# Row lists as byte offsets, and a lent column in every 6th group in place of every 8th

## The chip, the cores and the metric

The kernel runs on one core of a Trainium2 chip. The metric is the device time of one execution in microseconds (us); runs of the same kernel are compared by their median. The engines of the core are TensorE (PE), VectorE (DVE), ScalarE (ACT), GpSimd (POOL) and SyncE (SP); SP, ACT and POOL can issue DMAs.

## What is computed

Four graph layers over 12,500 nodes of 64 numbers and 200,000 edges sorted by target (dst), each followed by a layer norm of the sum with its input. Every layer needs the row x[src] of each edge:

```python
msg = x[src] * edge_weight[:, None]                 # layer 0
agg = jax.ops.segment_sum(msg, dst, num_segments=n)
...
msg = jax.nn.relu(x[src] + edge_attr)               # layer 1
agg = jax.ops.segment_sum(msg, dst, num_segments=x.shape[0])
...
x_i = node_features[dst]; x_j = node_features[src]  # layer 2
msg = jnp.concatenate([x_i, x_j - x_i], axis=-1) @ W.T + b
h = jax.ops.segment_sum(msg, dst, num_segments=node_features.shape[0])
...
h = x @ Wr                                          # layer 3: 8 attention relations
s = h @ a_src; d = h @ a_dst
e = jax.nn.leaky_relu(s[src] + d[dst], negative_slope=NEG_SLOPE)
...
x = _layernorm(x + layer(x), axis=-1)               # after each layer
```

## The kernel before

**Tiling.** The edges are cut into G = 196 groups of GE = 1024 edges: 128 partitions (P) by S = 8 columns. For layers 0, 1 and 2 there is one pass each over the 196 groups (`pass0`, `pass1`, `pass2` of each engine); a fourth stage serves layer 3. For every group POOL gathers the rows of its sources into the buffer `got` (a view of `gat`), which has Q = 4 slots: one indirect DMA (L823) per column, 128 rows of 256 bytes each, at the indices in `idx`. In pass 0 VectorE weights the rows, in pass 1 VectorE adds the edge attributes `ea` and ScalarE takes the relu (L977), in pass 2 the rows go to TensorE as they are. TensorE sums them by target with one-hot matrices, VectorE adds the sums into `sum_t`. Dense work on blocks of 896 nodes lies between groups of the same pass. A pass over a new table begins when the last block of the one before is stored.

**Lent columns.** In some groups POOL gathers only 7 columns; the eighth is "lent" to SP (list `LENT[0]`) or to ScalarE (`LENT[1]`). That engine fetches the 128 rows itself. In `lent_rows` it takes, in each of the SPREAD groups ahead of the lent one, a share of the column: one register load (L348) of as many source numbers from its list `side_i`, and then for each row one DMA of 256 bytes (L352) from the table to the buffer `side` at the row that the register names. `side` has two halves, which the lent groups use in turn. When the group's turn comes, `lent_column` waits until the slot is free and the 128 rows are there (L358 to L360), and copies the column from `side` to `got` with one DMA (L361). Before, SPREAD is 8: SP lends in groups 13, 21, ... 189 and ScalarE in 17, 25, ... 193, 23 groups each, and each step holds 16 rows. The row lists are the sources as they are; the register's number is multiplied by the row length at each row DMA.

**SP's step of a group** (`pass_io`): it waits until the gathers of group t-4 have landed and issues the load of the indices of group t (L611); in pass 1 it then waits until the slot of t-4 is free (it is freed by ScalarE behind its relu, L979) and issues the load of `ea` (L614); now and then a block's load (L622) or store (L626); then `lent_column` and `lent_rows`. POOL needs the indices of group t when it begins that group. **ScalarE's step** is `lent_column`, its own work for the group (`take`), and `lent_rows`, for the list position two groups ahead. Every queue is worked through in program order, written out group by group.

VectorE's stream has small preparations between the first groups of pass 0 (`keys` behind group 4, and others), and counts them on the semaphore `s_prep`, which SP's `store_keys` waits for in its step 12.

Of the kernel before, what the change touches and what calls it, by code (L numbers as in the profile page):

```python
# [4 lines left out]
N, E, D, R = 12500, 200000, 64, 8  # L5
# [4 lines left out]
Q = 4  # L10
# [30 lines left out]
LAST = READY + (NB - 1) * CH + CH + 3  # L41
SPREAD = 8
LENT = [range(SPREAD + Q + 1, G, SPREAD), range(SPREAD + Q + 5, G, SPREAD)]

# [6 lines left out]
def program(nc, x, src_p, src_l0, src_l1, dst_p, type_p, weight_p, dst_f, type_f, dst_c, dst_w, type_w, edge_attr, weights, out):  # L51
# [10 lines left out]
    with ExitStack() as ctx:  # L62
# [277 lines left out]
        def lent_rows(eng, w, n, t):  # L340

            for k, to in enumerate(LENT[w]):
                if not to - SPREAD <= t < to:
                    continue
                if n == 0 and k == 0 and t == to - SPREAD:
                    eng.wait_ge(s_load[1], 48)
                lo, hi = [4 * (P // 4 * (t - to + SPREAD + j) // SPREAD) for j in range(2)]
                _, row_of = nc.values_load_multi_w_load_instructions(  # L348
                    side_i[w][k:k + 1, lo:hi], engines=[eng.engine], min_val=0, max_val=N - 1,
                    skip_runtime_bounds_check_because="a source is the number of a node")  # L350
                for p, v in zip(range(lo, hi), row_of):
                    eng.dma_start(side[w][p:p + 1, k % 2, :], X[n][bass.ds(v, 1), :]).then_inc(s_side[w][k % 2], 16)  # L352

# [76 lines left out]

        X = [x, x1_d, x2_d, x2_d, x3_d, x3_d]
        Y = {0: x1_d, 1: x2_d, 3: x3_d, 5: out}
        NI = NB // 2
# [5 lines left out]
        def _(sp):  # L439
# [23 lines left out]
            def store_keys():  # L463
                sp.wait_ge(s_prep, 4)
                sp.dma_start(sdw[D:2 * D, 2 * R:4 * R], sdw[0:D, 0:2 * R]).then_inc(s_patch, 16)
                sp.dma_start(key_d[:, 0:G, :].rearrange(flat), src_i).then_inc(s_keyst, 16)
                sp.dma_start(dst16_d[0:EP].rearrange("(p t) -> p t", p=P), dst16).then_inc(s_keyst, 16)
# [1165 lines left out]
        def _(dve):  # L1633
# [45 lines left out]
            for table in range(3):  # L1679
# [7 lines left out]
                if table == 0:  # L1687
# [24 lines left out]
                               p_tr[0:D, 0, 0:2 * R].rearrange("d (r c) -> d c r", c=2)))  # L1712

            def keys():
                dve.wait_ge(s_load[3], 48)
# [160 lines left out]
            def pass0(it, c):  # L1876
# [22 lines left out]
                if isinstance(it, int) and it == 0:  # L1899
                    for at, take in ((4, keys), (6, falls_of_rows), (8, order_of_edges)):  # L1900
                        if c == at:
                            take()
# [686 lines left out]
```

## Time and profile before

| | us |
|---|---|
| median of 3 runs (8151.58 to 8158.55) | 8158.08 |
| the profiled execution: its own time | 8139.84 |
| the profiled execution: its span | 8137.8 |
| pass 0, from POOL's first gather to that of pass 1 | 11.0 to 1948.5 |
| pass 1 | 1948.5 to 3889.8 |
| pass 2 | 3889.8 to 5954.4 |
| fourth stage | 5954.4 to 8137.8 |

A page of the profile gives the busy time of each engine over the whole span; the stages have different limits, so the stretches of the three passes are read apart. Register, semaphore and DMA-issuing instructions are not counted as busy, so SP has no busy share at all and ScalarE's does not hold its row DMAs: how full these two queues are is read from the start times of their instructions and from what they wait for.

### The profile page before, as it was taken

To read this page: it belongs to the slowest core of one execution; us is meant where nothing else is said; L and a number is where in the kernel's file an instruction comes from. 1 tells how busy PE (TensorE), PEld (TensorE's weight loads), DVE (VectorE), ACT (ScalarE), POOL (GpSimd) and SP (SyncE) were. 2 spreads that over 40 slices of the span, in tenths; PEclk is the share of its full clock that TensorE was granted. 3 is DMA by queue.
4 is the path that set the end of the run, shared out by engine and by line. 5 is a ranking of instruction groups with operands and counts; after the bars stand their busy time and mean duration, and the time that the engine had idled before them with its cause. 6 is when DMAs were issued, how large, how long until landed. Compare 5 with 4: busy or idle time off the path is not lost. (4 is left out here: it accounts for less than half of the span.)

```text
span 8137.8 us, 113182 instructions
## 1 busy us (share of the span) xinstructions
PE 3608.0 (44%) x14426; PEld 2864.0 (35%) x14427; DVE 3087.4 (38%) x5799; ACT 992.0 (12%) x3180; POOL 5875.2 (72%) x6168
## 2 busy tenths in 40 slices
PE   3444343443444444444343444443623555555555
PEld 3333333333222222222222222222312454555555
DVE  3323232323223232323222222222444666666666
ACT  0000000000000000000000000000211233333333
POOL 7777777776777777777677777777357777777771
PEclk6555655555565566565666656666655666666657
DMA  2111111111222222222111111111344455555553
GB/s 60 33 33 33 33 33 33 33 33 41 58 60 60 60 60 60 60 59 54 28 30 32 31 31 31 32 30 32 109 145 108 125 143 134 143 136 140 141 138 95
DMA packets 626606, 554.60 MB, mean 68 GB/s; under 512 B 397662, under 2 KB 397708, under 8 KB 625841
## 3 DMA queue, kind: packets, MB, share of 16 engines
q0 software_dynamic: 196288, 207.81, 12.7%
q1 hardware_dynamic: 373568, 276.30, 12.1%
q10 hardware_dynamic: 55984, 63.18, 2.7%
q14 instruction: 638, 5.22, 0.2%
q8 instruction: 128, 2.10, 0.1%
HBM read 440.63 MB, written 100.74 MB: 67 GB/s over the span
## 5 line engine op out<-in xcount | busy, mean ns | idle before, releaser
L823 POOL DMA_INDIRECT gat<-x_d,idx x3044 | 2889.0, 949 | 983.6 <-issue 928.3
L823 POOL DMA_INDIRECT gat<-rel_d,idx x1568 | 1516.0, 967 | 639.8 <-issue 477.6
L823 POOL DMA_INDIRECT gat<-in_x,idx x1522 | 1444.5, 949 | 472.4 <-issue 464.0
L1341 PE MATMUL p_all<-oh,gat 128*128 128x256 f32 x1568 | 713.6, 634 | 1135.2 <-DMA gat<-x_d,idx 1115.0
L1341 PE MATMUL p_all<-oh,msg 128*128 128x256 f32 x1568 | 719.1, 638 | 1116.8 <-DVE oh L1757 701.3
L1327 PE MATMUL p_all<-oh,msg 128*66 128x128 f32 x3136 | 704.9, 418 | 1122.1 <-DVE oh L1757 1122.1
L1757 DVE SCALAR_TENSOR_TENSOR oh<-dstf,fine_col,p_b 128x512 f32<-128x512 f32 x1578 | 1105.0, 741 | 108.6 <-DVE sum_t L1856 92.4
L1327 PEld LDWEIGHTS p_all<-oh,msg 128*66 128x66 f32 x3136 | 639.6, 231 | 1184.4 <-DVE msg L1883 1164.1
L1341 PEld LDWEIGHTS p_all<-oh,gat 128*128 128x128 f32 x1568 | 482.4, 322 | 1363.0 <-DMA gat<-x_d,idx 1260.9
L1341 PEld LDWEIGHTS p_all<-oh,msg 128*128 128x128 f32 x1568 | 487.9, 326 | 1339.6 <-ACT msg L977 1233.9
L1856 DVE TENSOR_TENSOR sum_t<-sum_t,p_all 64x128 f32 x784 | 222.4, 284 | 1374.1 <-PE p_all L1341 1204.5
L1477 PE MATMUL p_b<-oh,msg 128*72 128x128 f32 x3136 | 653.9, 395 | 64.3 <-ACT msg L1084 35.8
L1934 DVE TENSOR_TENSOR ea<-ea,gat 128x512 f32<-128x512 f32 x196 | 137.4, 701 | 1317.4 <-issue 1022.4
L1477 PEld LDWEIGHTS p_b<-oh,msg 128*72 128x72 f32 x3136 | 591.8, 222 | 82.5 <-ACT msg L1084 60.9
L1466 PE MATMUL p_all<-trip_s,oht 128*128 x1616 | 138.9, 236 | 983.0 <-DVE oht L2105 982.6
L1882 DVE COPY msg<-edge_w 128x8 f32<-128x8 f32 x196 | 37.9, 193 | 1297.7 <-DMA gat<-in_x,idx 1090.5
L1466 PEld LDWEIGHTS p_all<-trip_s,oht 128*128 128x128 bf16 x1616 | 116.9, 166 | 1032.2 <-issue 1030.8
L1084 ACT ACTIVATE msg<-ea,edge_w 128x64 f32<-128x64 f32 x1568 | 392.7, 333 | 0.3
L977 ACT ACTIVATE msg<-ea 128x512 f32<-128x512 f32 x196 | 123.3, 629 | 1775.0 <-DVE ea L1934 1637.5
L2105 DVE TENSOR_SCALAR oht<-drow,half_col 128x1024 bf16<-128x1024 int16 x202 | 100.1, 496 | 466.3 <-ACT trip L1069 323.7
L990 ACT ACTIVATE work<-p_all 65x896 f32<-65x896 f32 x14 | 12.8, 914 | 1903.7 <-PE p_all L1257 1503.8
L1069 ACT ACTIVATE trip<-gat 128x8 f32<-128x8 f32 x196 | 41.9, 214 | 1139.9 <-DMA gat<-rel_d,idx 1109.6
(276 smaller groups left out, 3477.0 us busy)
## 6 DMA issues: line engine op xcount, KB each, us to landing
trip<-x_d SPq DMA_DIRECT2D x5888, 0.2 KB
trip<-x_d ACTq DMA_DIRECT2D x5888, 0.2 KB
he_d<-gat ACTq DMA_DIRECT2D x196, 288.0 KB
ea<-he_d SPq DMA_DIRECT2D x196, 288.0 KB
ea<-in_edge_attr SPq DMA_DIRECT2D x196, 256.0 KB
drow<-dst_d SPq DMA_DIRECT2D x196, 256.0 KB, 3.5
gat<-x_d,idx POOLq DMA_INDIRECT x3044
trip<-in_x ACTq DMA_DIRECT2D x2944, 0.2 KB
```

What stands on the lines that cost most here:

```text
L823: nc.gpsimd.indirect_dma_start(out=gat[:, q, s, :] if width == HROW else got[:, q, s, :], out_offset=None, in_=table, in_offset=bass.Indir ...
L977: nc.scalar.activation(msg_d[:, c % 2, :, :], ea[:, c % Q, :, :], ACT.Relu).then_inc(s_msg, 1)
L1069: nc.scalar.activation(score[0:P, bass.ds(t + 1, 1), 0, :].rearrange("p a s -> p (a s)"), gat[:, q, :, D], ACT.Copy).then_inc(s_scan_copy, 1)
L1084: ins = nc.scalar.activation(msg[:, u, s, 0:D], hre[:, u, s, 0:D], ACT.Identity, scale=edge_w[:, bass.ds(a, 1), s])
L1327: ins = nc.tensor.matmul(p_sum[0:width, c % 2, 0:W], lhs(s), oh[:, c % 2, s, :], start=(s == 0), stop=(s == S - 1))
L1341: ins = nc.tensor.matmul(p_sum[:, c % 2, 0:2 * W], rows_of(s), oh[:, c % 2, s:s + 2, :].rearrange("p s w -> p (s w)"), start=(s == 0), sto ...
L1466: ins = nc.tensor.matmul(p_sum[:, 0, s * 6 * R:(s + 1) * 6 * R], oht_tile[:, :, s], table, start=True, stop=True)
L1477: ins = nc.tensor.matmul(p_b[0:HROW, 0, 0:W], msg[:, u, s, :], oh[:, u, s, :], start=(s == 0), stop=(s == S - 1))
L1757: return vec.scalar_tensor_tensor(out=oh[:, u, cut, :], in0=bc(dst.unsqueeze(2), P, S // 2, W), scalar=fine_col[0:P, bass.ds(at, 1)], in1= ...
L1856: ins = vec.tensor_tensor(part, part, p_sum[half(k), (c - 1) % 2, k * W:(k + 1) * W], ALU.add)
L1934: vec.tensor_tensor(ea[:, q, :, :], ea[:, q, :, :], got[:, q, :, :], ALU.add).then_inc(s_pre, 1)
L2105: vec.tensor_scalar(oht[:, :], drow[:, u, :], half_col[:, bass.ds(w, 1)], None, ALU.is_equal).then_inc(s_oh[3][0], 1)
```

## The change

SPREAD becomes 6, and the lent groups become 17, 23, ... 191 for SP and 20, 26, ... 194 for ScalarE: 30 each, 60 in all in place of 46. A column's 128 rows are cut into steps of 20, 20, 24, 20, 20 and 24 rows. VectorE multiplies both lists once by 256, the bytes of a row, behind group 2 of pass 0 (`row_bytes`), and counts `s_prep` one further; SP and ScalarE wait for that count before their first list load, and `store_keys` waits for 5 in place of 4. The row DMA takes the table as a flat array of bytes and the register as the offset in it.

```diff
-SPREAD = 8
-LENT = [range(SPREAD + Q + 1, G, SPREAD), range(SPREAD + Q + 5, G, SPREAD)]
+SPREAD = 6
+LENT = [range(SPREAD + Q + 7, G, SPREAD), range(SPREAD + Q + 10, G, SPREAD)]
...
                 if n == 0 and k == 0 and t == to - SPREAD:
-                    eng.wait_ge(s_load[1], 48)
+                    eng.wait_ge(s_prep, 5)
                 lo, hi = [4 * (P // 4 * (t - to + SPREAD + j) // SPREAD) for j in range(2)]
-                _, row_of = nc.values_load_multi_w_load_instructions(
-                    side_i[w][k:k + 1, lo:hi], engines=[eng.engine], min_val=0, max_val=N - 1,
-                    skip_runtime_bounds_check_because="a source is the number of a node")
-                for p, v in zip(range(lo, hi), row_of):
-                    eng.dma_start(side[w][p:p + 1, k % 2, :], X[n][bass.ds(v, 1), :]).then_inc(s_side[w][k % 2], 16)
+                _, at = nc.values_load_multi_w_load_instructions(
+                    side_i[w][k:k + 1, lo:hi], engines=[eng.engine], min_val=0, max_val=4 * D * (N - 1),
+                    skip_runtime_bounds_check_because="a source is the number of a node, here in bytes of its row")
+                for p, v in zip(range(lo, hi), at):
+                    eng.dma_start(side[w][p:p + 1, k % 2, :].bitcast(u8), X_bytes[n][bass.ds(v, 4 * D)].unsqueeze(0))\
+                        .then_inc(s_side[w][k % 2], 16)
...
+        u8 = mybir.dt.uint8
+        X_bytes = [t.rearrange("n d -> (n d)").bitcast(u8) for t in X[0:3]]
...
             def store_keys():
-                sp.wait_ge(s_prep, 4)
+                sp.wait_ge(s_prep, 5)
...
+            def row_bytes():
+                dve.wait_ge(s_load[1], 48)
+                for w in range(2):
+                    ch.add(vec.tensor_single_scalar(side_i[w], side_i[w], 4 * D, op=ALU.mult))
+                ch.wait()
+                dve.sem_inc(s_prep, 1)
...
-                    for at, take in ((4, keys), (6, falls_of_rows), (8, order_of_edges)):
+                    for at, take in ((3, row_bytes), (4, keys), (6, falls_of_rows), (8, order_of_edges)):
```

SP's queue in pass 1, at a step that holds a lent column, before (`ISA` at L352 is the multiplication of the register, `trip` is the buffer that holds the lists and `side`):

```order
L611 DMA idx<-in_src_p 128x8 [waits s_gat1]
L614 DMA ea<-in_edge_attr 128x512 [waits s_free1]
L360 ISA [waits s_side0_1,s_free1]
L361 DMA gat<-trip 128x64
L348 TENSOR_LOAD trip
L352 ISA
L352 DMA trip<-x_d 1x64
```

The last two rows stand 16 times in every step of before. The same place after the change, with the step behind it:

```order
L614 DMA idx<-in_src_p 128x8 [waits s_gat3]
L617 DMA ea<-in_edge_attr 128x512 [waits s_free3]
L361 ISA [waits s_side0_1,s_free3]
L362 DMA gat<-trip 128x64
L348 TENSOR_LOAD trip
L352 DMA trip<-x_d 1x256 x20
```

The order of the kinds is the same; the multiplication is gone from each row, and one register load is followed by 20 or 24 rows in place of 16.

VectorE's queue in pass 0 between groups 2 and 3, after the change (the rows at L1720 are new, the others stand as before):

```order
L1767 SCALAR_TENSOR_TENSOR oh<-dstf,fine_col,p_b 128x512 x2
L1857 ISA [waits s_msg,s_agg0]
L1857 TENSOR_TENSOR sum_t<-sum_t,p_all 66x128
L1720 TENSOR_SCALAR trip<-trip 30x128 [waits s_load1,s_vch]
L1720 TENSOR_SCALAR trip<-trip 30x128
L1892 COPY msg<-edge_w 128x8 [waits s_vch,s_gat0]
```

Both multiplications stand ahead of the instruction that waits for the gathers of group 3.

## Rows read from the trace of the kernel before

**Rows 1.** Page, costliest groups: busy, mean ns of one, idle before, releaser.

```profile
L1882 DVE COPY msg<-edge_w 128x8 f32<-128x8 f32 x196 | 37.9, 193 | 1297.7 <-DMA gat<-in_x,idx 1090.5
```

**Rows 2.** Passes 0, 1, 2: length; busy PE, PEld, DVE, ACT, POOL; clock, DMA share, GB/s.

```profile
11.00:1920.00 1909.00, 782.05 (x3617) 716.24 (x3617) 597.54 (x1306) 38.41 (x55) 1444.52 (x1522) 0.60 0.16 34
1948.00:3864.00 1916.00, 815.60 (x1937) 542.86 (x1937) 583.55 (x1091) 141.74 (x235) 1450.72 (x1522) 0.60 0.25 59
3889.00:5793.00 1904.00, 777.55 (x1755) 512.43 (x1755) 435.96 (x861) 11.88 (x13) 1438.33 (x1522) 0.62 0.15 31
```

**Rows 3.** Waits of POOL over the whole span: us in total, times, longest.

```profile
POOL gat L823 <- issue: 1869.9, 6130, 0.3
POOL gat L823 <- SPq L638: 55.3, 2, 29.0
```

**Rows 4.** Waits of SP's queue, pass 1, 2300 to 3600, and its issues there.

```profile
SPq L614 <- ACTq L979: 70.8, 74, 2.2
SPq L359 <- DMA trip<-x_d: 7.2, 12, 0.9
SPq L611 <- DMA gat<-x_d,idx: 6.1, 18, 0.8
...
trip<-x_d SPq DMA_DIRECT2D x2141, 0.2 KB
ea<-in_edge_attr SPq DMA_DIRECT2D x133, 256.0 KB
```

**Rows 5.** Order of time on SP, pass 1: start, us, line, DMAs in a row.

```profile
2990.59 6.50 SPq L352 DMA_DIRECT2D trip<-x_d  x16
2997.14 0.36 SPq L611 DMA_DIRECT2D idx<-in_src_p  x1
...
3006.44 0.36 SPq L611 DMA_DIRECT2D idx<-in_src_p  x1
...
3070.16 6.88 SPq L352 DMA_DIRECT2D trip<-x_d  x16
```

**Rows 6.** SP's instructions of line L352, 2300 to 3600: ns min/median/max.

```profile
L352 SPq MOVE trip<-x_d x2141: 29/29/38, 2300.3 to 3599.9; - x195
L352 SPq DMA_DIRECT2D trip<-x_d x2141: 224/228/308, 2300.4 to 3600.0; - x195
L352 SPq FUSED_REGOPS  x2140: 37/37/42, 2300.7 to 3599.8; - x195
```

**Rows 7.** Register loads: 16 words on SP, one word on SP and VectorE.

```profile
L348 SPq TENSOR_LOAD <-trip x133: 1137/1188/1997, 2307.6 to 3592.7; - x133
...
L386 SPq TENSOR_LOAD <-falls_i x1: 451/451/451, 8134.2 to 8134.2; - x1
...
L376 DVEq TENSOR_LOAD <-first_i x789: 297/304/1045, 34.4 to 8082.9; - x198
```

**Rows 8.** SP's lent column, and POOL's gather ahead of the landing at 3006.44.

```profile
L361 SPq DMA_DIRECT2D gat<-trip x69: 490/491/498, 120.6 to 5701.1; - x69
...
3004.82 0.94 POOL L823 DMA_INDIRECT gat<-x_d,idx  x1 [0.31 <-issue]
```

**Rows 9.** SP's waits and issues, pass 0, 300 to 1700, then pass 2, 4100 to 5300.

```profile
SPq L611 <- DMA gat<-in_x,idx: 144.8, 120, 1.9
...
idx<-in_src_p SPq DMA_DIRECT2D x145, 4.0 KB
...
SPq L611 <- DMA gat<-x_d,idx: 84.6, 72, 1.9
SPq L360 <- DVEq L1977: 50.1, 15, 4.2
...
idx<-in_src_p SPq DMA_DIRECT2D x123, 4.0 KB
```

**Rows 10.** Order of time on ScalarE, pass 1.

```profile
2998.36 6.05 ACTq L352 DMA_DIRECT2D trip<-x_d  x16
3007.22 0.63 ACT L977 ACTIVATE msg<-ea 128x512 f32<-128x512 f32 x1 [10.36 <-DVE ea L1934]
```

## The prediction

> **What bounds the kernel now.** I read the stretches of the three passes first. In each, POOL runs 1522 gathers over the whole length: 1909, 1916 and 1904 us, that is 1.2543, 1.2589 and 1.2510 us from one gather to the next, of which some 0.95 us are busy [rows 2]. Then what POOL waits for: 6130 times 0.3 us of its own issue, 1869.9 us in all, and no engine, save at the two pass ends (55.3 us together) and outside these passes [rows 3]. So in passes 0 to 2 POOL's gathers are the bound, and a gather taken from POOL is worth one such period, as long as the queues that feed POOL keep its pace. The chain that ended last covers only the last 40 us of the span and says nothing of these passes.
>
> So the second reading is SP's queue, which hands POOL the indices and fetches lent rows. In pass 1, between 2300 and 3600, it issued 133 loads of `ea`, one a group: 9.77 us a group. It waited 70.8 us for free slots and 6.1 us for landings [rows 4], 0.58 us a group; it works the other 9.20. SP is 94% full where POOL is called the bound. That is what the reader is to see: the gather saved moves work to the queue with the least room.
>
> **The gathers taken away.** 60 lent groups against 46: 14 gathers fewer in each pass, 14 x (1.2543 + 1.2589 + 1.2510) = 52.7 us. Where the lists run, two groups in six are lent, so POOL's group falls to (48 - 2)/6 = 7.667 gathers: 9.62, 9.65 and 9.59 us in passes 0, 1 and 2.
>
> **A row DMA on SP.** Nine bursts of 16 rows in a stretch of pass 1 take 6.49 to 6.88 us, mean 6.63 (the first and the last: [rows 5]); less the last DMA's 0.228 us over 15 steps this is 0.427 us a row. The row's records are 37 ns for the multiplication, 29 for a MOVE and 228 for the DMA [rows 6], 0.294 together; the other 0.133 are three hand-overs. One of them, from a DMA to the next instruction, shows alone: 2990.59 + 6.50 = 2997.09, and the index load starts at 2997.14 [rows 5], 0.05 us. The other two have 0.0415 each. Without the multiplication a row has MOVE, DMA, the hand-over behind a DMA and one short one: 0.029 + 0.228 + 0.05 + 0.0415 = 0.3485 us. The MOVE stays in the sum: every row DMA has one, the static DMAs have none, and the offset still comes from a register. A group now holds 128/6 = 21.33 rows: 7.43 us, against 16.1 x 0.427 = 6.87 in pass 1 (16 x 0.427 = 6.83 in the others). So the cheaper row does not pay for a third more of them: +0.56 us a group in pass 1, +0.60 in passes 0 and 2. Ends for the row: 0.33, if both hand-overs shrink to 0.035 (it was 0.29 without any), and 0.352.
>
> **The register load.** No row shows a load of 20 or 24 words. One of 16 takes 1.188 us on SP, one of a single word 0.451 there (once, at the end) and 0.304 on VectorE [rows 7]. Between SP's two rows a word costs (1.188 - 0.451)/15 = 0.049 us; 5.33 more words cost 0.26 us a group. Ends: nothing, if the time goes by the instruction, and 0.40, if 16 words cost 1.188 in proportion. I take 0.26, from the two rows of the same engine.
>
> The Trainium skill, "Runtime: NRT & Kernel Launch", section "Instruction fetch mechanics", gives some 200 ns a register for register loads, even in bulk. By it 16 words would take 3.2 us; the row shows 1.188, so the trace does not agree here.
>
> **The lent column** takes SP 0.49 us [rows 8], some 0.65 with its two semaphore instructions, and it waits for its own last rows 7.2 us in 12 cases, 0.6 [rows 4]. Every 6 groups in place of 8: 1.25 x (1/6 - 1/8) = +0.05 us a group.
>
> **The sum for SP.** Pass 1: 9.20 + 0.56 + 0.26 + 0.05 = 10.07 us, against POOL's 9.65. Pass 0: 1400/145 less waits of 144.8/145 is 8.66 [rows 9]; 8.66 + 0.60 + 0.26 + 0.05 = 9.57 against 9.62. Pass 2: 1200/123 less (84.6 + 50.1)/123 is 8.66 [rows 9], so 9.57 again, against 9.59. So SP just keeps up in passes 0 and 2, and in pass 1, where it also loads `ea`, it falls behind 0.42 us in each of the 174 groups between the first lent one and the last step with rows: 74 us. POOL feels that late. SP loads the indices of group t when t-4 has landed, so POOL has three groups, 29 us, ahead of it. Of that go 1.6 us (the index load of 3006.44 [rows 5] follows a gather begun at 3004.82 [rows 8]) and the index load's own flight, 1 to 3 us by estimate; 25 are left. 74 - 25 = 49 us come back as waits of POOL for indices. Behind group 190 SP has no more rows and catches up, so the end of the pass does not move further.
>
> Total: -52.7 + 49 = -4 us. The profiled run of 8139.84 would give 8136; it lies 18 us below the median of the runs shown, 8158.08, and the median would be **8154 us**.
>
> **What costs nothing.** VectorE's two multiplications touch 30 x 128 numbers each; its nearest small row takes 193 ns, and ahead of such instructions VectorE idled 1297.7 us in 196 groups [rows 1], so under 1 us behind group 2 lies in that wait. Nor can it gain. SP's and ScalarE's new wait is for that count: SP first needs it in its step 11, and behind it stand the indices of group 12. `keys`, which completes the count, follows group 4. ScalarE's row takes (6.05 - 0.22)/15 = 0.39 us [rows 10]; without the multiplication and its hand-over, some 0.07 us, 21.33 rows take 6.9 us where 16 took 6.2, with 0.3 for longer register loads. Its rows of 2998.36 end at 3004.41 and its next relu is at 3007.22 [rows 10]: the 2.8 us of idle in that step become some 1.8. If that cover were gone, slots would come free later, with three groups to spare. The DMA engines are 15 to 25% busy [rows 2]; the bytes stay the same.
>
> **Rivals.**
> *SP keeps pace.* If the register load does not grow with its words (9.81 in pass 1: 28 us behind, 25 forgiven) or the row falls to 0.335 and the load by less than 0.2 us, POOL stays the bound in all passes: 8158 - 53 = 8105 to 8122. For it: the load's words may come in one read; against it: 0.3 to 0.45 us for one word, 1.188 for 16.
> *SP's list load decides (slower).* Place: the register load at the head of each step of pass 1. If a word costs 0.074 us (0.40 a group) and the row 0.352, SP needs 10.07 + 0.14 + 0.07 = 10.28 us: 0.63 x 174 - 25 = 85 us in pass 1, and 9.78 in passes 0 and 2, 0.16 to 0.19 behind, 3 to 8 us each. Together -52.7 + 96 = +43: 8201. It is slower than before from 10.10 us a group on, (52.7 + 25)/174 above POOL, and slower by 0.2% from 10.19.
> *The row is paced by the DMA issue, not by its instructions.* Then it stays at 0.427 and the change does not do what it says: SP needs 11.75, 11.25 and 11.25 us, and the loss is 340 + 259 + 264 us: about 8970. Against it: the hand-overs of SP and ScalarE differ (0.427 and 0.39 a row) while both use the same DMA engines, so each queue seems to pay for its own instructions.
> *Words past the sixteenth come one by one.* Then each of the 5.33 costs a load of one word, 0.304 us [rows 7], 1.62 in place of 0.26, and SP needs 11.43, 10.93 and 10.93 us: losses 285 + 203 + 208 less 52.7, some 8800. Against it: the built program has one register load a step, of 20 or 24 words. By the skill's 200 ns a register it would be 1.07 us and some 8510.
>
> **How the numbers follow.** Forecast (SP gives back most of the gain in pass 1 alone, 8122 to 8185): 0.58. SP keeps pace: 0.18. Dear list load (8185 to 8215): 0.13. DMA-paced row or something between, 8215 and more: 0.07. Words one by one: 0.02. Left for the unforeseen: 0.02. About 0.2%, 16 us, is what a measurement of this kernel can tell from no change: under 8142 is faster, over 8174 slower. Of the forecast's 0.58 some 0.16 lie below 8142 (a row of 0.342 saves 24 us) and 0.04 above 8174. Faster 0.16 + 0.18 = 0.34; slower 0.04 + 0.13 + 0.07 + 0.02 = 0.26; same 0.40. The range reaches from the first rival's 8105 to 8200, the end of the second.
>
> **What would show it.** Bursts of 20 and 24 rows on SP of 6.85 and 8.24 us (19 and 23 x 0.3485 + 0.228), no multiplication among them; a register load of 1.38 to 1.58 us; pass 0 and pass 2 each some 17 us shorter; pass 1 some 31 longer, with waits of POOL for indices of some 49 us from about group 80 on, and SP without waits for free slots there. If pass 1 too is shorter by 17, the register load or the row is cheaper than I take it. If POOL waits for indices in passes 0 and 2, they are dearer. It would be wrong altogether if POOL's 1.25 us a gather changed.

## The result, and the profile after

The changed kernel takes **8177.93 us** (median of 8 runs, 8171.31 to 8185.45); the kernel before, run beside it on the same chip, takes 8152.45 (8148.14 to 8158.55). The ratio is 1.003, interval 1.0021 to 1.004: slower by 25 us, where 4 us less were forecast. The profiled run took 8174.76 us, 34.9 above the profiled run of before; its span is 8172.9.

The three passes, cut at POOL's first and last gathers. Columns as in [rows 2]: the stretch, its length, then busy time and count of PE, PEld, DVE, ACT and POOL, the granted clock, DMA share and GB/s.

```profile
10.80:1914.00 1903.20, 776.22 (x3617) 711.90 (x3617) 596.40 (x1308) 38.40 (x55) 1442.70 (x1508) 0.60 0.17 35
1943.50:3908.00 1964.50, 814.55 (x1937) 541.10 (x1937) 589.69 (x1091) 141.77 (x235) 1443.68 (x1508) 0.60 0.25 58
3934.00:5822.00 1888.00, 780.40 (x1755) 514.46 (x1755) 436.23 (x861) 11.88 (x13) 1425.89 (x1507) 0.60 0.16 31
```

From the first gather's start to the last one's the passes last 1902.0, 1963.7 and 1886.6 us; before they lasted 1907.6, 1914.0 and 1901.4. So pass 0 gained 5.6, pass 2 gained 14.8, and pass 1 lost 49.7. All three lost 14 gathers. Two things stand out. Pass 1 is where the time went, as forecast, but more of it. And pass 0 gained a third of its 17.6 us, which no wait for indices explains.

What POOL waited for in pass 1 (1943 to 3920): us in total, times, longest. Before there was only its own issue and the pass end [rows 3].

```profile
POOL gat L826 <- issue: 441.1, 1445, 0.3
POOL gat L826 <- DMA idx<-in_src_p: 79.0, 60, 3.6
POOL gat L826 <- SPq L641: 29.7, 1, 29.7
```

The second line is new. Less the 0.305 us that each gather needs for its issue anyway, 60.7 us are lost there: POOL stands because its indices aren't there. The first such wait is at 2561 us, at gather 488 of the pass, in group 63. In passes 0 and 2 there is none but one of 8.2 us at the start.

What SP's queue waited for in pass 1 between 2300 and 3600, the whole answer, to lay beside [rows 4]:

```profile
SPq L360 <- DMA trip<-x_d: 33.4, 21, 2.1
```

The 70.8 us of waits for free slots are gone. SP issued 128 groups' loads in these 1300 us, 10.16 us a group, and waits only for rows that it has itself just asked for. It is now the bound of this pass.

SP's row instructions and list loads there (ns min/median/max), and two of its steps in order of time (start, us, line, DMAs in a row), to lay beside [rows 5, 6, 7]:

```profile
L352 SPq DMA_DIRECT2D trip<-x_d x2740: 227/228/465, 2299.8 to 3599.9; - x196
L352 SPq MOVE trip<-x_d x2739: 29/29/38, 2300.1 to 3599.8; - x196
```

```profile
L348 SPq TENSOR_LOAD <-trip x128: 1371/1624/2427, 2306.5 to 3594.1; - x128
```

```profile
2601.09 7.73 SPq L352 DMA_DIRECT2D trip<-x_d  x24
2608.87 0.36 SPq L614 DMA_DIRECT2D idx<-in_src_p  x1
2609.28 0.43 SPq L617 DMA_DIRECT2D ea<-in_edge_attr  x1
2611.27 6.45 SPq L352 DMA_DIRECT2D trip<-x_d  x20
2617.77 0.36 SPq L614 DMA_DIRECT2D idx<-in_src_p  x1
```

No multiplication stands among the rows any more; the row is as short as was hoped, and still a step of SP is full from end to end.

**A second effect, in POOL's own rows.** Before and after, most gathers take 0.944 us, but in these two passes some take up to 1.47. Summed over all gathers of a pass, what they take less 0.944 each was 7.8 us in pass 0 and 14.0 in pass 1 before, and is 19.1 and 20.2 after. With it the passes add up: pass 0 is -17.6 + 11.3 = -6.3 us (measured -5.6), pass 1 is -17.6 + 60.7 + 6.2 = +49.3 (measured +49.7). Not all of these 11.3 + 6.2 = 17.5 us is long gathers. Those of over 0.95 us account for 8.7 and 14.8 us before and 17.1 and 18.3 after, so for +8.4 and +3.5, 11.9 together. The other 5.6 us is that in this profile the ordinary gather, too, took 2 ns more (945.4 ns against 943.4, the mean of those up to 0.95 us), in pass 2 as well. The edit does not bring that along: in e12 below, with the same passes 0 and 2, it is 943.5. What holds the long gathers is the subject of half of the experiments.

### The profile page after: what moved, and what is told of

It is laid out like the page before. It is cut to its first block and busy times, and to the rows that moved or that the text cites. A ratio compares the mean times of both kernels' runs of the same rounds, so it can differ in the third digit from the quotient of the medians.

```text
span 8172.9 us, 106357 instructions
## 1 busy us (share of the span) xinstructions
PE 3629.7 (44%) x14426; PEld 2880.2 (35%) x14427; DVE 3093.6 (38%) x5801; ACT 993.6 (12%) x3180; POOL 5854.9 (72%) x6126
## 5 line engine op out<-in xcount | busy, mean ns | idle before, releaser
L1767 DVE SCALAR_TENSOR_TENSOR oh<-dstf,fine_col,p_b 128x512 f32<-128x512 f32 x1578 | 1105.3, 741 | 107.7 <-DVE sum_t L1866 90.3
```

The costliest lines, as they stand in the source:

```text
L1767: return vec.scalar_tensor_tensor(out=oh[:, u, cut, :], in0=bc(dst.unsqueeze(2), P, S // 2, W), scalar=fine_col[0:P, bass.ds(at, 1)], in1= ...
```

## The experiments

The theories at the start. **A**: in pass 1 SP has more work a group than POOL, and the index waits are the loss. **B**, a rival that came up with the first runs: the faster rows themselves cost something, even where no gather is taken away. Each kernel is compared with runs of the kernel before on its own chip; there that kernel took 8130 to 8133 us (8152 beside the result). Pass lengths are from the first gather's start to the last one's, in one profiled run; "held back" is the sum over a pass's gathers of what they take less 0.944 us.

**e0: the kernel before, profiled again beside such runs.** No edit.

> The kernel before, unchanged, for a second profile: how much the length of its passes moves by itself. If the lengths of passes 0 and 1 are a fixed property of the program, 1908 and 1914 us from first to last gather within 2 us, with 17 and 31 gathers of over 1.1 us. If the long gathers come by chance phase against VectorE (below), the counts move from run to run.

8128.89 us, with passes of 1905.1, 1902.6 and 1902.0, held back 5.3 and 2.7 us in passes 0 and 1. The profiled run shown of before was 11 us longer, and held back 13.8 us more in these two passes: even between two executions of the same code the difference lies in this term. The gathers over 1.1 us, 17 and 31 there, are 11 and 8 here, so their number is no fixed property of the program.

**e2: every 6th group, rows still multiplied.** One half of the change, on the kernel before.

```diff
-SPREAD = 8
-LENT = [range(SPREAD + Q + 1, G, SPREAD), range(SPREAD + Q + 5, G, SPREAD)]
+SPREAD = 6
+LENT = [range(SPREAD + Q + 7, G, SPREAD), range(SPREAD + Q + 10, G, SPREAD)]
```

> A lent column in every 6th group with the multiplication kept at each row. Theory A: a row costs SP 0.424 in place of 0.334 us, 21.33 rows 1.9 us a group more than in the changed kernel: some 12.1 us a group in pass 1 and 11.5 in passes 0 and 2 against POOL's 9.6, so waits for indices in all three passes, 400 + 300 + 300 us, total 9050 to 9150. Rival (a row is paced by the DMA issue and the multiplication lies beside it): as the changed kernel, 8178.

It took 9029.58 us in one run, a little under what was expected. POOL's waits over its whole span:

```profile
POOL gat L823 <- issue: 1710.2, 5605, 0.3
POOL gat L823 <- DMA idx<-in_src_p: 1094.7, 484, 8.5
```

The second line holds the loss: 947 us after the issue's share, 938 of them in the three passes (287, 374 and 277). Once SP is the bound, every us that it is behind comes back. So the offsets are needed for six; the question is what they cost.

**e1 and e1b: offsets, a column every 8th group.** The other half of the change; no gather is taken away. e1b is e1 with the count `s_prep` of the lists' wait one lower, since in e1 the first list, needed earlier here, made POOL wait 6.1 us once.

```diff
-SPREAD = 6
-LENT = [range(SPREAD + Q + 7, G, SPREAD), range(SPREAD + Q + 10, G, SPREAD)]
+SPREAD = 8
+LENT = [range(SPREAD + Q + 1, G, SPREAD), range(SPREAD + Q + 5, G, SPREAD)]
...
-                    eng.wait_ge(s_prep, 5)
+                    eng.wait_ge(s_prep, 4)
```

> Byte offsets alone, a lent column in every 8th group as before. Theory A (SP has no room in pass 1): no gather is removed and SP gets some 16 x 0.09 = 1.4 us a group of room it does not need, so the time is that of before, 8147 to 8158, and POOL waits for indices in no pass. Theory B (the row DMAs themselves slow POOL's gathers, which were 11 us longer in pass 0 of the changed kernel): with as many rows as before pass 0 runs 1908 us from first to last gather, as before; if it is the faster bursts that slow them, 1913 or more, and the total is 10 to 20 us above before.

> Offsets alone at every 8th group, the first list load waiting for the multiplied lists (s_prep 4) and not for VectorE's keys behind them (s_prep 5), which in the run before cost POOL one wait of 6 us at step 5 of pass 0. Start theory: all of the 31 us above before come from that and what it shifts, so the time is that of before within 5 us. Pace theory: faster bursts of row DMAs let the landings fall elsewhere against VectorE's work, passes 0 and 1 stay some 8 us longer each, total 15 to 25 us above before.

e1 took 8164.09 us (1.0039, 1.0025 to 1.0053), e1b 8155.26 (1.0032, 1.002 to 1.0045). The offsets alone make the kernel slower; in e1b POOL waits for no indices behind the start. Pass 1 of e1b lasts 1922.5 us, 20 more than in e0, and POOL is busy for it. Pass 1 of e0 and of e1b (columns as above, POOL's busy time is the last with a count):

```profile
1945.00:3850.00 1905.00, 808.67 (x1937) 541.94 (x1937) 582.74 (x1091) 141.75 (x235) 1439.42 (x1522) 0.62 0.27 59
```

```profile
1948.00:3872.00 1924.00, 817.05 (x1937) 547.96 (x1937) 582.62 (x1091) 141.75 (x235) 1458.61 (x1521) 0.60 0.28 59
```

The gathers take 19.2 us more, 1458.61 against 1439.42, although the second window holds one fewer. A group of e1b in order of time shows how (start, us, engine, line, operation, idle before and its releaser):

```profile
3011.29 0.94 POOL L826 DMA_INDIRECT gat<-x_d,idx  x1 [0.30 <-issue]
3012.54 0.94 POOL L826 DMA_INDIRECT gat<-x_d,idx  x1 [0.30 <-issue]
...
3013.60 0.69 DVE L1944 TENSOR_TENSOR ea<-ea,gat 128x512 f32<-128x512 f32 x1 [5.82 <-DMA gat<-x_d,idx]
3013.79 1.32 POOL L826 DMA_INDIRECT gat<-x_d,idx  x1 [0.30 <-issue]
3014.21 1.40 DVE L1767 SCALAR_TENSOR_TENSOR oh<-dstf,fine_col,p_b 128x512 f32<-128x512 f32 x2
...
3015.42 0.94 POOL L826 DMA_INDIRECT gat<-x_d,idx  x1 [0.31 <-issue]
```

VectorE's add starts at 3013.60, ends at 3014.29, and the gather that begins in between, at 3013.79, ends at 3015.11, 0.82 us after the add. This is not one case. Between 300 and 3900 us of e1b, 119 such operations of VectorE (the adds of pass 1 and the weightings of pass 0) end 0.15 to 0.66 us after the start of a gather, and that gather ends 0.816 us after them, with a standard deviation of 0.002; in e4, below, it is 152 cases and the same two numbers. All 78 gathers of over 1.1 us in that stretch of e1b are of this kind, and all 67 of the changed kernel and all 38 of the kernel before. By these numbers a gather runs its first 0.944 - 0.816 = 0.128 us, then stands until VectorE has done. An add that starts while a gather runs leaves it at 0.944 us. The one-hots of L1767 don't hold a gather either: 213 gathers of e4's pass 1 began under one, and none took more than 0.947.

Around the start of a gather it is the add that gives way. In e1b, 18 such operations started within 0.03 us ahead of a gather; they took 0.729 to 0.752 us in place of 0.69, and no gather among these more than 0.947. One of them:

```profile
3542.63 0.75 DVE L1944 TENSOR_TENSOR ea<-ea,gat 128x512 f32<-128x512 f32 x1 [6.64 <-issue]
3542.66 0.94 POOL L826 DMA_INDIRECT gat<-x_d,idx  x1 [0.30 <-issue]
```

The Trainium skill, "SBUF — State Buffer", section "SBUF: two separate sides", says that VectorE and GpSimd share one pair of SBUF ports under an exclusive lock, which a VectorE instruction with two SBUF inputs takes as well, and that the loser stands for the whole of the other's instruction. The page says so for a GpSimd instruction that reads SBUF, as a gather reads its indices. The rows agree where VectorE was first: the add reads `ea` and `got` from SBUF, the one-hots one operand from SBUF and one from PSUM. Where the gather was first they agree only in part: VectorE stood for some 0.06 us at the gather's start, and not for the whole of its 0.944.

What the offsets change is when the add starts. It waits until its group's last gather is reported as landed. Counted from the end of that gather, the add of pass 1 starts after 1.64 us in the kernel before (median; 1.71 in e0), and after 2.43 us in e1b. POOL starts a gather every 1.25 us, so those 0.7 us carry most adds from a harmless place, 0.2 us into a gather, to 0.76 us, where they reach over the start of the next one. That is theory B, in a form that can be tested: the pace of the rows sets when the landing is reported, the report sets the add, the add holds the gather.

**e6 and e8: offsets of 8 with a multiplication left in.** e6 stores a quarter of the byte offset and addresses 4-byte words, which puts one multiplication back into each row. e8 puts it back by hand and keeps the addressing in bytes.

```diff
-                    eng.dma_start(side[w][p:p + 1, k % 2, :].bitcast(u8), X_bytes[n][bass.ds(v, 4 * D)].unsqueeze(0))\
+                    eng.dma_start(side[w][p:p + 1, k % 2, :], X_flat[n][bass.ds(v, D)].unsqueeze(0))\
```

```diff
-                    eng.dma_start(side[w][p:p + 1, k % 2, :].bitcast(u8), X_bytes[n][bass.ds(v, 4 * D)].unsqueeze(0))\
+                    eng.dma_start(side[w][p:p + 1, k % 2, :].bitcast(u8), X_bytes[n][bass.ds(v * 4, 4 * D)].unsqueeze(0))\
...
-                    ch.add(vec.tensor_single_scalar(side_i[w], side_i[w], 4 * D, op=ALU.mult))
+                    ch.add(vec.tensor_single_scalar(side_i[w], side_i[w], D, op=ALU.mult))
```

> As the run with offsets at every 8th group and no early wait, but the lists hold numbers of 4-byte words and each row multiplies its register once (by 4) again, so a row costs SP some 0.41 us as before while VectorE's preparation of the lists and the flat view of the table stay. Pace theory: back to before within 5 us. If the preparation or the flat view costs: as the run without the multiplication, 15 to 25 us above before.

> As e1b (offsets, a column every 8th), but the list holds a quarter of the offset and each row multiplies it by 4; the rows are still addressed as bytes. It parts the two things in which e1b and e6 differ. If it is the pace of the rows that moves VectorE's add into the start of a gather: rows near 0.43 us, VectorE's add about 1.7 us behind the end of its group's last gather, under 20 gathers over 1.1 us in pass 1, pass 1 at 1905 us, time as before (within 5 us). If it is the addressing in bytes: rows near 0.43 us, the add 2.4 us behind, about 64 such gathers, pass 1 at 1922 us, time 25 us above before.

e6 took 8126.94 us (0.9997, 0.9987 to 1.0007), e8 8138.45 in its one run, 7 us above the median of before. Pass 1 lasts 1904.8 and 1905.4, with 14 and 16 gathers over 1.1 us, and the add starts 1.78 us behind its group's last gather in both. Pass 1 of e8:

```profile
1946.80:3853.50 1906.70, 810.59 (x1937) 542.90 (x1937) 582.74 (x1091) 141.75 (x235) 1442.33 (x1522) 0.61 0.26 59
```

POOL's 1442.33 us are those of e0, within 3. So it is the pace of the rows and not their addressing: one multiplication more in each row, and 17 us of pass 1 are back. Single profiles scatter, as e0 shows, but the kernels part cleanly: with a column in every 8th group of pass 1, e0, e6, e8 and e12 hold back 2.7 to 5.6 us there, with rows that multiply, and e1, e1b, e4, e4b and e9 22.8 to 28.6, with rows that don't. Only the profiled run of before, with 14.0, lies between.

The traces narrow down what is late. The last DMA packet of a group's last gather ends 1.18 us behind the end of the gather in e0, e8 and e1b alike (medians of groups 20 to 189 of pass 1). The last count on the semaphore that the add waits for comes at 1.63 us in e0, 1.70 in e8 and 2.35 in e1b, and the add starts within 0.1 us of it. So the packets end no later; the report of their landing comes later. It is the same for the row DMAs: the last count of a column's last row on SP comes 1.50 us behind its issue in e0, 1.65 in e8 and 2.61 in e1b (medians of 16 columns, 2300 to 3600). Why faster rows delay these counts is open.

**e9: the add as another operation.** As e1b, but with VectorE's three-operand form; the weighting of pass 0 gets the same form.

```diff
-                    vec.tensor_tensor(ea[:, q, :, :], ea[:, q, :, :], got[:, q, :, :], ALU.add).then_inc(s_pre, 1)
+                    vec.scalar_tensor_tensor(out=ea[:, q, :, :], in0=ea[:, q, :, :], scalar=1.0, in1=got[:, q, :, :],
+                                             op0=ALU.mult, op1=ALU.add).then_inc(s_pre, 1)
```

> As e1b, but VectorE's add of pass 1 and its multiplication of pass 0 are the operation with a scalar and two tensors (times 1.0, then the add or the product) in place of the tensor-tensor one, with the same two operands in SBUF. If what holds the gathers is that VectorE reads two operands from SBUF: gathers still end 0.816 us behind VectorE's operation where they start under it, some 64 over 1.1 us in pass 1, time as e1b (1.003 of before). If it is that one operation: no gather over 1.1 us beside it, pass 1 near 1902 us, time about 25 us under e1b, at or a little under before (0.999 to 1.000).

8160.54 us (1.0032, 1.0021 to 1.0043), as e1b. Pass 1 lasts 1928.3 with 78 gathers over 1.1 us, and 128 times between 300 and 3900 us the gather ends 0.817 us behind the new operation. Its row, in pass 1 between 2300 and 3600 (busy us, mean ns, idle before):

```profile
L1767 DVE SCALAR_TENSOR_TENSOR oh<-dstf,fine_col,p_b 128x512 f32<-128x512 f32 x266 | 186.7, 743 | 3.2
L1945 DVE SCALAR_TENSOR_TENSOR ea<-ea,gat 128x512 f32<-128x512 f32 x132 | 91.6, 694 | 894.5 <-issue 677.4 <-DMA gat<-x_d,idx 217.1
```

The two rows are the same operation and the same size; the first, with one operand in PSUM (`p_b`), holds no gather, the second does. So it is not the kind of operation; of what sets the two rows apart, the two operands in SBUF are what the holding operations share. Nor is it that the add reads the buffer which the gathers fill: in pass 2 of the changed kernel the gathers over 0.97 us, six, all start under an operation on `xs` and `deg`, and end 0.812 to 0.820 us behind it. One of them:

```profile
4774.90 0.62 DVE L1995 TENSOR_TENSOR work<-xs,deg 128x448 f32<-128x448 f32 x1
4774.95 1.38 POOL L826 DMA_INDIRECT gat<-x_d,idx  x1 [0.30 <-issue]
```

Two operands in SBUF are not the only way to hold a gather: in the first groups of pass 0, one that started under the CAST `typef<-trip`, with a single operand, took 1.64 us and ended 0.816 behind it (before, at 66.27).

**e10: half of the one-hots ahead of the add.** As e1b, but in pass 1 one of the two one-hots stands between the landing and the add.

```diff
-                    vec.tensor_tensor(ea[:, q, :, :], ea[:, q, :, :], got[:, q, :, :], ALU.add).then_inc(s_pre, 1)
-                    one_hots(1, it, c)
+                    one_hots(1, it, c, [0])
+                    vec.tensor_tensor(ea[:, q, :, :], ea[:, q, :, :], got[:, q, :, :], ALU.add).then_inc(s_pre, 1)
+                    one_hots(1, it, c, [1])
```

> As e1b, but in pass 1 VectorE makes the first half of its one-hots (0.744 us) between the landing and the add, so the add starts some 0.75 to 0.8 us later against POOL's gathers. Shifted by 0.8 us, the starts of the add in e1b's trace would hold the gathers of pass 1 back by 12.5 us in all in place of 30.5 (worked out as the end of the add less the start of the gather less 0.128 us, where positive). If gathers wait for VectorE's add: pass 1 at about 1905 us in place of 1922.5, some 25 gathers over 1.1 us in place of 64, time about 18 us under e1b (1.001 of before). If the longer gathers come of anything that the faster rows do to POOL or to the DMA engines: pass 1 stays at 1922, time as e1b or later.

8148.38 us (1.0018, 1.0009 to 1.0028): 16.6 us above its before, where e1b was 24.8 above. In pass 1, 33 gathers are over 1.1 us in place of 64, and the sum held back is 15.1 us in place of 22.8; the pass lasts 1914.9 against 1922.5. The sign is right and the size about half of the 18 us expected. The 12.5 us that were to be left are not far from the 15.1; it is the 30.5 us at the start of the reckoning that were too many, where 22.8 were measured. They count 14 adds of e1b that start up to 0.045 us ahead of a gather, which give way to it, as shown above, and hold nothing. Nothing but the order of VectorE's work differs from e1b, so the place of the add is shown to matter.

**e7: the one-hots of pass 0 ahead of the landing.** On the changed kernel.

```diff
+                    one_hots(0, it, c)
                     landed_rows(dve, 0, t)
...
-                    one_hots(0, it, c)
```

> The changed kernel with VectorE's one-hots of a group of pass 0 ahead of its wait for the rows in place of behind the weighting. Phase theory (gathers of over 1.1 us all lie over VectorE's weighting and one-hots right behind a landing; 39 of them cost some 16 us in pass 0): with less VectorE work in that place few remain, pass 0 falls from 1902 to 1888 to 1894 us, passes 1 and 2 as in the changed kernel. If the long gathers come from the row DMAs, pass 0 stays at 1900 to 1904.

8165.25 us in one run, 1.0043 of before there, no better than the changed kernel's 1.003. Pass 0 came to 1897.0 us, held back 14.4, where 1888 to 1894 was expected, and pass 1 to 1969.1, with its index waits. That is a miss. Pass 0 of e4, e4b, e11 and e12, which have the changed kernel's loop there, lasts 1895.5 to 1900.2 us with 12.9 to 17.4 held back, so the edit shows no effect. It fits the rows above: the one-hots that it moves hold no gather, and what starts the weighting is still the landing.

**e3: the lent column behind the step's rows.** On the changed kernel, for theory A. SP and ScalarE copy a lent column only after they have asked for the next step's rows, so that they don't wait for the last ones.

```diff
+                if t == to - SPREAD and n * len(LENT[w]) + k > 1:
+                    eng.wait_ge(s_lent[w], 16 * (n * len(LENT[w]) + k - 1))
...
-                        lent_column(sp, 0, n, it * BODY + c)
                         lent_rows(sp, 0, n, it * BODY + c)
+                        lent_column(sp, 0, n, it * BODY + c)
```

> The changed kernel with the copy of a lent column behind the rows of its step in place of ahead of them (on SP, and on ScalarE behind its work), so that the last rows have landed when it is waited for. Theory A: SP waited 33.4 us in 21 cases for its own last rows between 2300 and 3600, 0.27 us a group; without that its group in pass 1 falls from 10.16 to 9.89 us and the 61 us of waits for indices to some 18: total 8130 to 8140. If the waits for indices do not come from SP's full queue, 8178.

8125.2 us (0.9991, 0.9981 to 1.0). POOL's waits in pass 1, 1930 to 3880:

```profile
POOL gat L828 <- issue: 449.3, 1472, 0.3
POOL gat L828 <- SPq L643: 28.3, 1, 28.3
POOL gat L828 <- DMA idx<-in_src_p: 26.4, 35, 2.0
```

The waits for indices fell from 79.0 to 26.4 us (15.7 without the issue's share), pass 1 from 1963.7 to 1916.5. SP shows no wait at all between 2300 and 3600. So the wait for its own last rows, some 1.6 us every sixth group, was what put SP so far behind. That is theory A, and the point of its price: a quarter of a us a group. Pass 0 came out 6.8 us longer than in the changed kernel, 1908.8 with 26.3 held back.

**e4 and e4b: every 6th in passes 0 and 2, every 8th in pass 1.** The other proof of A: the extra columns are left out where SP is full. The two are the same kernel on two chips.

```diff
-SPREAD = 6
-LENT = [range(SPREAD + Q + 7, G, SPREAD), range(SPREAD + Q + 10, G, SPREAD)]
+SPREADS = [6, 8, 6]
+LENTS = [[range(17, G, 6), range(20, G, 6)], [range(13, G, 8), range(17, G, 8)], [range(17, G, 6), range(20, G, 6)]]
...
```

The rest of the edit gives pass 1 its own row lists, which VectorE multiplies by 256 as well.

> The changed kernel with every 8th group in pass 1 alone (passes 0 and 2 stay at every 6th, offsets in all). Theory A: pass 1 has 14 gathers more and no waits for indices: 1914 us from first to last gather as before in place of 1964; total 8178 - 50, 8120 to 8135. Theory B: passes 0 and 2 keep their 1902 and 1887 us, where 14 gathers fewer alone would give 1890 and 1884, and pass 1 runs 1914.

> e4 again, beside e12 on the same chip: 0.9994 of before, pass 1 at 1926 us. Where e12 differs from it, the one multiplication a row in pass 1 does.

8128.67 us (0.9994, 0.9984 to 1.0003) and 8126.79 (0.9997, 0.9988 to 1.0006). No index waits are left, yet the kernel is no faster than before, although passes 0 and 2 lost 14 gathers each: 1900.2 and 1884.2 us. Pass 1, expected at 1914, takes it back: 1926.3 and 1924.0, with 26.5 and 24.3 us held back.

**e11: e4 with e10's order.**

```diff
-                    vec.tensor_tensor(ea[:, q, :, :], ea[:, q, :, :], got[:, q, :, :], ALU.add).then_inc(s_pre, 1)
-                    one_hots(1, it, c)
+                    one_hots(1, it, c, [0])
+                    vec.tensor_tensor(ea[:, q, :, :], ea[:, q, :, :], got[:, q, :, :], ALU.add).then_inc(s_pre, 1)
+                    one_hots(1, it, c, [1])
```

> As e4 (every 6th in passes 0 and 2, every 8th in pass 1, offsets) with e10's order of VectorE's work in pass 1. Worked out in the same way from e4's trace: gathers of pass 1 held back by 8.5 us in place of 31, pass 1 at about 1904 us in place of 1926, time some 22 us under e4: 0.997 of before. If the longer gathers have another cause, as e4: 0.999 to 1.000.

8120.75 us (0.9984, 0.9975 to 0.9993): faster than before, by 11 us where some 24 were expected (0.997). Pass 1 lasts 1917.8, held back 18.0 in place of 26.5. Here more was left than the 8.5 reckoned with; why was not followed up.

**e12: e4 with the multiplication left in pass 1.** Both causes taken away where they bite.

```diff
-                    eng.dma_start(side[w][p:p + 1, k % 2, :].bitcast(u8), X_bytes[n][bass.ds(v, 4 * D)].unsqueeze(0))\
+                    eng.dma_start(side[w][p:p + 1, k % 2, :].bitcast(u8), X_bytes[n][bass.ds(v if n != 1 else v * 4, 4 * D)].unsqueeze(0))\
...
-                        ch.add(vec.tensor_single_scalar(lists_i[m][w], lists_i[m][w], 4 * D, op=ALU.mult))
+                        ch.add(vec.tensor_single_scalar(lists_i[m][w], lists_i[m][w], (4 * D, D)[m], op=ALU.mult))
```

> As e4 (every 6th in passes 0 and 2, every 8th in pass 1), but pass 1's lists hold a quarter of the offset and its rows multiply it by 4, so its rows come at 0.43 us as before, while passes 0 and 2 keep the whole offsets. If the pace of the rows in pass 1 is all that e4's pass 1 lost (1926.3 us against 1904.8 and 1905.4 in the two kernels with multiplied rows): pass 1 at 1905, pass 0 at 1900, pass 2 at 1884, time 21 us under e4, 0.997 of before. If passes of every 6th column carry a loss into the next pass, or pass 1's loss has another cause: pass 1 over 1915, 0.999 of before.

**8106.33 us** (8101.55 to 8109.95; before 8131.37): 0.9971, 0.996 to 0.9982. Against the kernel before it gains where the changed kernel loses. Its passes 0 and 1, and pass 1 of e4b beside it, from the same chip:

```profile
10.80:1909.30 1898.50, 772.47 (x3617) 708.02 (x3617) 594.81 (x1310) 38.28 (x55) 1438.36 (x1508) 0.60 0.19 35
1937.00:3842.50 1905.50, 810.23 (x1937) 537.09 (x1937) 582.32 (x1091) 141.79 (x235) 1440.74 (x1522) 0.61 0.27 59
```

```profile
1938.00:3863.20 1925.20, 810.72 (x1937) 540.01 (x1937) 582.25 (x1091) 141.75 (x235) 1461.06 (x1522) 0.61 0.27 58
```

One multiplication more in each row, on two engines that are not the bound, takes 20.3 us off POOL's busy time in pass 1 (1461.06 to 1440.74) and 20.5 off the kernel. Nothing of passes 0 and 2 is carried over. Against e0, e12 is 7.7 us shorter in pass 0, 1.3 longer in pass 1 and 18.7 shorter in pass 2, -25.1 in all, which is the 25.0 of the medians. Pass 0 still leaves 14.8 us in held gathers.

## Why the prediction was wrong

**The bound was read rightly.** POOL's gathers set passes 0 to 2 before. Fourteen fewer were worth their 17.5 us where nothing else changed: in pass 2, 18.7 in e12, and 14.8 in the profile of after, whose ordinary gathers took those 2 ns more. There was no index wait in passes 0 and 2, and the forecast of 9.57 us for SP against 9.62 and 9.59 stands, at least by its sign.

**SP in pass 1: the mechanism was right, its terms were off both ways.** Forecast 10.07 us a group, measured 10.16.
- *The row* was forecast at 0.3485 us. Steps of 20 and 24 rows take 6.60 and 7.92 us in the mean (85 and 42 of them) where 6.85 and 8.24 were forecast; less 0.228 over 19 and 23 steps this is 0.335. Less the DMA's 0.228 and the MOVE's 0.029, 0.078 are left for two hand-overs taken as 0.0915. This gives back 0.3 us a group; the lower end, 0.33, was nearly met.
- *The register load* was forecast to grow by 0.26 us. It takes 1.43 us for 20 words and 1.65 for 24 (medians; 1.188 for 16 [rows 7]), within the 1.38 to 1.58 for the short step and above it for the long one. In the mean it grew by 0.33.
- *The lent column* is the term that was mis-sized most. I took its wait for the engine's own last rows as 0.6 us, from 12 cases [rows 4], and so +0.05 us a group. The rows show 33.4 us in 21 waits, 1.59 each and at every column. With 1/6 of that a group it is 0.26 us where 7.2/133 = 0.05 were: +0.21 from the wait alone. A fuller queue is not the reason: SP in e2, which is as full but multiplies its rows, waits 11.5 us in 17 cases there, 0.68 each. What changed is when the landing is reported. The count of a column's last row came 1.53 us behind its issue before and 1.60 in e2, and comes 2.57 behind it after (medians, 2300 to 3600), one us later, as the wait is. The faster rows, which the forecast credited with 0.3 us a group, delay the report of their own landing, and the forecast took the wait for it as given. e3 shows the weight of it: without the wait the index waits fall from 60.7 to 15.7 us.
- With these three terms the sum gives some 10.05; about 0.1 us a group of the 10.16 is not accounted for.
- *What POOL loses* was forecast as 49 us from about group 80 on, and is 60.7 from group 63 on. By the rule of the forecast 10.16 us give (10.16 - 9.65) x 174 - 25 = 64. So the rule held, and 12 of the 39 us between the 8136 that the sum gave for the profiled run and its 8174.76 are here.

**Two steps failed: the wait for the lent column's rows, above, and the fixed price of a gather.** The prediction ended on "It would be wrong altogether if POOL's 1.25 us a gather changed", and that is what happened. It took 1.2543, 1.2589 and 1.2510 us [rows 2] as prices of three passes and did not ask why they differ. They differ by gathers that VectorE holds back: 7.8 and 14.0 us in passes 0 and 1 are 0.005 and 0.009 us a gather, and pass 2, where VectorE has no such operation behind a landing, has 1.6 us. So the bound engine's own time hung on when another engine's work falls, and the change moved that. In the result the long gathers cost 8.4 us more in pass 0 and 3.5 more in pass 1, 11.9 together; with the 2 ns of the ordinary gathers it is the 17.5 above. e1b shows the full size: 25 us for the offsets alone. "VectorE's two multiplications" did cost nothing, as forecast: e6 and e8 keep them, and e6 takes 0.9997 of before. It was VectorE's add, which the diff doesn't touch, that came to cost. Both failed steps go back to one thing that the prediction left out: the faster rows make DMAs report their landing later, by 1 us for the last row and by 0.7 for the gather where e1b is set beside e0.

**The rest.** From the profiled run of before, -52.7 + 60.7 + 17.5 makes +25.5; the profile shows +29.3 over the three passes and another 5.7 between and behind them, which I did not follow up, and the medians of the runs beside each other show +25.5. That two of these agree is chance: the profiled run of before lies 12.6 us under its median and that of after 3.2. Nor does it bear the forecast out that 8178 us lies within its 8122 to 8185, since the change was to gain 4 us and cost 25, partly by an effect that the forecast had excluded. Of the rivals none is what happened. "SP's list load decides" had the right sign and a loss in pass 1 of some size, but by 0.40 us a group for the list; it was 0.33, with a shorter row. "The row is paced by the DMA issue" is out: the row fell to 0.335. That 20 and 24 words come in one load, and not one by one, the 1.43 and 1.65 us show. ScalarE, which was said to have room, had none. Before, its relu starts 0.03 us behind VectorE's add (median over pass 1); in the changed kernel 5.3 us behind it, and 16.8 at most, in group 60. Its 24 rows take 7.81 us in the mean of 43 steps, and the count of its last row comes 2.85 us behind the issue, where it was 1.72. In the step below (start, us, engine, line, in order of time) the rows take 8.34 us, and the relu that the add released long before follows 0.04 us behind them. SP felt little of it: one wait of 4.6 us, at 2143, for a slot that ScalarE freed late, and none between 2300 and 3600. But ScalarE fell behind while POOL still kept its pace, up to group 60, so it too had more than 9.65 us of work a group. e3 takes the wait for the last rows from both engines, and its relu starts 0.2 us behind the add.

```profile
2999.13 8.34 ACTq L352 DMA_DIRECT2D trip<-x_d  x24
2999.24 0.69 DVE L1944 TENSOR_TENSOR ea<-ea,gat 128x512 f32<-128x512 f32 x1 [6.27 <-issue]
3007.51 0.63 ACT L980 ACTIVATE msg<-ea 128x512 f32<-128x512 f32 x1 [9.04 <-issue]
```

## What to carry to other kernels

Where one engine is busy from end to end, look at the spread of its instructions and not at their mean: here the few that are longer than the rest had their cause on another engine, and a change that moved that engine's work moved the bound. A wait for a DMA that was read before a change is no price for it after a change to how fast DMAs are issued; here the report of a landing came up to a us later. And a faster helper is no gain by itself: here the kernel gained by keeping the slow rows in the one pass that could not use fast ones.

## What the hardware showed that was not expected

- An indirect gather of POOL that starts under a VectorE operation with two SBUF operands ends 0.816 us after that operation (standard deviation 0.002; 119 cases in e1b, 152 in e4; 0.818 and 99 cases in the changed kernel), in place of 0.944 us after its own start. With one operand in PSUM there is no hold (213 cases in e4).
- The reverse is short: an add that starts within 0.03 us ahead of a gather takes 0.73 to 0.75 us in place of 0.69 (18 cases in e1b), and the gather its 0.944.
- A row DMA addressed by a register costs SP 0.335 us when the register holds the byte offset, 0.427 with one multiplication: 0.09 us, of which the multiplication itself is 0.037.
- A register load from SBUF costs SP 1.19, 1.43 and 1.65 us for 16, 20 and 24 words, 0.06 us a word.
- With faster row DMAs on two queues the landing of DMAs is reported later: the last count of a gather comes 2.35 us behind the gather's end in e1b against 1.63 in e0, that of a lent column's last row 2.61 us behind its issue against 1.50. The gather's last packet ends at 1.18 us in both. Why is open.
